# Selective scan over eight chunks: the B product of every second state moved to ScalarE, one C product on VectorE, and the order of stages set by times

### What does this kernel compute?

```python
x = x + attn_a(layernorm(x))          # a linear recurrence with 128 states, output 1024 wide
x = x + ffn(layernorm(x), w)          # ternary weight 1024x1024
x = x + attn_b(layernorm(x))          # below
x = x + ffn(layernorm(x), w)

# attn_b: D_INNER 2048, D_STATE 16
xc = silu(conv4(x_branch)); dt = sigmoid(...) * 0.099 + 0.001
def step(h, inp):
    dt_t, B_t, C_t, x_t = inp
    dA = jnp.exp(dt_t[:, :, None] * A[None])
    h = dA * h + (dt_t * x_t)[:, :, None] * B_t[:, None, :]
    y_t = jnp.sum(h * C_t[:, None, :], axis=-1)
    return (h, y_t)
y = (ys + x_conv * D_param) * silu(z_branch)
return y @ W_out
```

### What does the change do?

Other engines for B and C products, another way to write the order.

The kinds of the 16 states go from 6 B products on PE, 10 on POOL, and 4 C products on DVE, to 8 B products through ACT (kind A), 8 on POOL (G, R), and 1 C product on DVE (R); POOL has the other 15. For kind A, ACT scales the transposed v by B, a scalar on each partition of time, into `s_vb`, and PE transposes the result into the PSUM slot. The diagonals `s_db` are gone. The ring grows from five steps to six. The norm statistics leave DVE: l1, l3, l4 and two new stages go to POOL, l2 to ACT, and the Ln and Exp of ACT are replaced by a power on POOL. Constant scales replace small tiles. Every stage has a time in units of a step, and the order is their sort; the tables of offsets are new, so that nearly every stage of the front, post, pair and step stands elsewhere. The choice between the two shared PSUM banks goes by the stage that empties them.

```diff
-NW, NBB, NCB = 5, 3, 4
-KIND = "GRPGPRPGPRPGPGRG"
-BPE = [n for n in range(NST) if KIND[n] in "PQ"]
+NW, NBB, NCB, NVB = 6, 3, 4, 2
+KIND = "GAGAGAGAGAGAGARA"
+BACT = [n for n in range(NST) if KIND[n] == "A"]
 BPOOL = [n for n in range(NST) if KIND[n] in "GR"]
-CDVE = [n for n in range(NST) if KIND[n] in "QR"]
+CDVE = [n for n in range(NST) if KIND[n] == "R"]
...
+STEP = {'bB': 4.2, 'gb': 2.44, 'ab': 1.875, 'pb': 0.56, 'bC': 0.93, 'e': 0.945, 'c': 0.77, 'cc': 0.71, 'z': 1.515, 'zs': 2.715}
...
+def put(tl, key, *stages):
+    tl.extend((key, len(tl) + i, st) for i, st in enumerate(stages))
...
+def step_stages(tl, i, c, p, n, nch, o):
+
+    kind = KIND[n]
+    if kind in "GR":
+        put(tl, i - o["bB"], ("bB", c, p, n))
+        put(tl, i - o["gb"], ("gb", c, p, n))
+    else:
+        g = max(i - o["ab"], i - n - PAIR["dm"] + PAIR["dms"] + PAIR["ve"] + 0.01)
+        put(tl, g, ("ab", c, p, n, 0), ("ab", c, p, n, 1))
+        put(tl, max(i - o["pb"], g + 0.02), ("pb", c, p, n, 0), ("pb", c, p, n, 1))
+    put(tl, i - o["bC"], ("bC", c, p, n))
+    for jj in range(2):
+        put(tl, i - o["e"] + 0.32 * jj, ("e", c, p, n, jj))
+        put(tl, i + 0.5 * jj, ("s", c, p, n, jj))
+        if kind == "R":
+            put(tl, i + o["c"] + 0.5 * jj, ("c", c, p, n, jj))
+    if c + 1 < nch:
+        put(tl, i + o["cc"], ("cc", c, p, n))
+    if kind != "R":
+        put(tl, i + o["z"], ("z", c, p, n))
+    put(tl, i + o["zs"], ("zs", c, p, n))
...
+    return [st for _, _, st in sorted(tl)]
...
-                        pe.wait_ge(*after("ve", c, p, jj))
-                        pe.wait_ge(*after("db", c, BPE.index(n), 1))
+                        pe.wait_ge(*after("ab", c, p, n, 1))
                         if s >= 2:
                             pe.wait_ge(*after(*emptied(s - 2, jj)))
                         for tb in range(NB):
-                            last = pe.matmul(SLOT(s, jj)[:, 128 * tb:128 * (tb + 1)], s_vt[:, TC * jj + 128 * tb:TC * jj + 128 * (tb + 1)],
-                                             tile(s_db, BPE.index(n))[:, 128 * tb:128 * (tb + 1)], start=True, stop=True)
+                            last = pe.matmul(SLOT(s, jj)[:, 128 * tb:128 * (tb + 1)], VB(anum(c, p, n))[:, 256 * tb + 128 * jj:256 * tb + 128 * (jj + 1)],
+                                             s_ident[:, :], is_transpose=True, start=True, stop=True)
...
+                    elif k == "ab":
+
+                        _, c, p, n, q = st
+                        i = anum(c, p, n)
+                        act.wait_ge(*after("be", c))
+                        for jj in range(2):
+                            act.wait_ge(*after("ve", c, p, jj))
+                        if i >= NVB:
+                            act.wait_ge(*after("pb", *astep(i - NVB), 1))
                         for tb in (2 * q, 2 * q + 1):
-                            last = act.activation(s_db[:, TC * i + 128 * tb:TC * i + 128 * (tb + 1)], s_ident[:, :], AF.Copy,
-                                                  scale=s_bt[:, 32 * tb + BPE[i]:32 * tb + BPE[i] + 1])
+                            last = act.activation(VB(i)[:, 256 * tb:256 * (tb + 1)], s_vt[:, 256 * tb:256 * (tb + 1)], AF.Copy,
+                                                  scale=s_bts[c % 2][:, NST * tb + n:NST * tb + n + 1])
                         last.then_inc(sem[k], 1)
...
-                    elif k == "ln":
+                    elif k == "l2":
...
+                    elif k == "rs":
+                        _, c, w = st
+                        pool.wait_ge(*after("l5", c, w))
+                        pool.tensor_tensor(stat(w, 6), stat(w, 5), s_power[:, :], ALU.pow).then_inc(sem[k], 1)
```

More of the change, by code:

```diff
@@ L25 @@
 LN_EPS = 1e-5
-NW, NBB, NCB = 5, 3, 4
-KIND = "GRPGPRPGPRPGPGRG"
-BPE = [n for n in range(NST) if KIND[n] in "PQ"]
+NW, NBB, NCB, NVB = 6, 3, 4, 2
+KIND = "GAGAGAGAGAGAGARA"
+BACT = [n for n in range(NST) if KIND[n] == "A"]
 BPOOL = [n for n in range(NST) if KIND[n] in "GR"]
-CDVE = [n for n in range(NST) if KIND[n] in "QR"]
-def put(tl, slot, *stages):
-    tl.setdefault(slot, []).extend(stages)
-def ln_table(tl, c, w, sq0, step, t):
+CDVE = [n for n in range(NST) if KIND[n] == "R"]
+NORM = {'small': 0.05, 'app': 0.725, 'tp': 0.9, 'te': 1.0}
@@ new lines @@
+POST = {'t': 3.5, 'half': 8.25, 'oa': 2.0, 'ob': 1.0, 'lw': 6.5, 'sq': 4.5, 'lag': 3.5, 'fm': 0.25, 'ff': 1.25, 'yo': 2.5, 'rl': 90.0, 'or': 2.05}
+END = {'t': 3.5, 'half': 8.5, 'oa': 2.0, 'ob': 1.0, 'lw': 6.5, 'sq': 2.0, 'lag': 2.0, 'fm': 0.5, 'ff': 5.25, 'yo': 2.5, 'or': 2.0}
+PAIR = {'dd': 13.0, 'wz': 4.1, 'dm': 6.45, 'dms': 1.45, 'dh': 0.55, 'v': 1.75, 'vt': 3.9, 've': 4.2, 'zm': 7.0, 'zms': 1.95, 'zt': 0.5, 'g': 1.25,
+        'dx': 2.33, 'yg': 1.6, 'ygs': 0.1, 'yt': 2.6, 'ye': 2.85}
+STEP = {'bB': 4.2, 'gb': 2.44, 'ab': 1.875, 'pb': 0.56, 'bC': 0.93, 'e': 0.945, 'c': 0.77, 'cc': 0.71, 'z': 1.515, 'zs': 2.715}
@@ L48, in ln_table, with norm_stages @@
+def put(tl, key, *stages):
+    tl.extend((key, len(tl) + i, st) for i, st in enumerate(stages))
+def norm_stages(tl, c, w, t, step, lag):
     for b in range(NB):
         if w == "A":
-            put(tl, sq0 + step * b - 1, ("sm", c, w, b))
-        put(tl, sq0 + step * b, ("sq", c, w, b))
+            put(tl, t + step * b - 0.5, ("sm", c, w, b))
+        put(tl, t + step * b, ("sq", c, w, b))
+    t += step * (NB - 1) + NORM["small"]
     if w != "A":
-        put(tl, t - 1, ("l1", c, w))
+        put(tl, t, ("l1", c, w), ("l0", c, w))
@@ L54, in ln_table @@
     put(tl, t, ("l2", c, w))
[L55 to L58, removed]
+    put(tl, t + 0.1, ("l3", c, w), ("l5", c, w), ("rs", c, w), ("l4", c, w))
+    t += lag
     for b in range(NB):
[L60 to L66, removed]
+        put(tl, t + NORM["app"] * b, ("app", c, w, b))
+        put(tl, t + NORM["tp"] + NORM["app"] * b, ("tp", c, w, b))
+        put(tl, t + NORM["te"] + NORM["app"] * b, ("te", c, w, b))
@@ L68, in ffn_table, with ffn_stages @@
+    return t + NORM["te"] + NORM["app"] * (NB - 1)
+def ffn_stages(tl, c, w, t, step):
     for b in range(NB):
         for h in range(2):
[L70 to L75, removed]
-    for b in range(NB):
[L78 to L87, removed]
-    for b in range(NB):
[L89 to L92, removed]
@@ L95, in ffn_spread, with post_stages @@
-def ffn_spread(tl, c, w, t):
+            g = t + step * (2 * b + h)
+            put(tl, g, ("fm", c, w, b, h))
+            put(tl, g + FFN["fr"], ("fr", c, w, b, h))
+def post_stages(tl, c, t, o):
+    for h in range(2):
+        for b in range(NB):
+            g = t + o["half"] * h + o["oa"] * b
+            put(tl, g, ("oa", c, h, b))
+            put(tl, g + o["ob"], ("ob", c, h, b))
+            put(tl, g + o["or"], ("or", c, h, b))
+        for e in range(2):
+            put(tl, t + o["half"] * h + o["lw"] + e, ("lw", c, 2 + 2 * h + e))
+    e = norm_stages(tl, c, "D", t + o["half"] + o["sq"], o["oa"], o["lag"])
+    e += o["fm"]
+    ffn_stages(tl, c, "D", e, o["ff"])
+    for b in range(NB):
+        put(tl, e + o["ff"] * (2 * b + 1) + o["yo"], ("yo", c, b))
+    return e
@@ L97, in ffn_spread, with front_stages @@
+def front_stages(tl, c, t, o):
+    for b in range(NB):
+        put(tl, t + o["xi"] * b, ("xi", c, b))
+    if c:
+        for i in range(3):
+            put(tl, t + 0.5 * i, ("dq", c, i))
+    e = norm_stages(tl, c, "A", t + o["sqa"], o["xi"], o["lag"])
+    put(tl, e + o["xp"], ("xp", c))
+    put(tl, e + o["xp"] + o["xs"], ("xs", c))
+    put(tl, e + o["xp"] + o["xs"] + o["hab"], ("hab", c))
+    t = e + o["xp"] + o["xs"] + o["hab"] + o["ya"]
     for b in range(NB):
         for h in range(2):
-            g = t + 5 * (2 * b + h) // 2
@@ L100, in ffn_spread @@
-            put(tl, g, ("fm", c, w, b, h))
-            put(tl, g + 2, ("fr", c, w, b, h))
-def post_table(tl, c, t):
-    for h in range(2):
+            g = t + o["yas"] * (2 * b + h)
+            put(tl, g, ("ya", c, b, h))
+            put(tl, g + o["ra"], ("ra", c, b, h))
+    e = norm_stages(tl, c, "B", t + o["ra"] + o["yas"] + o["sqb"], 2 * o["yas"], o["lag"])
+    e += o["fm"]
+    ffn_stages(tl, c, "B", e, o["ff"])
+    for b in range(NB):
+        put(tl, e + o["ff"] * (2 * b + 1) + o["pk"], ("pk", c, b))
@@ new lines, in front_stages, with heavy_stages @@
+    return norm_stages(tl, c, "C", e + o["ff"] + FFN["fr"] + o["sqc"], 2 * o["ff"], o["lag"])
+def heavy_stages(tl, c, t, o):
+    for j in range(NJ):
+        s = t + o["j"] * j
+        put(tl, s - o["wx"], ("wx", c, j), ("dg", c, j))
+        put(tl, s, ("ix", c, j), ("hl", c, j))
+        put(tl, s + o["xb"], ("xb", c, j))
+        put(tl, s + o["cv"], ("ho", c, j), ("cv", c, j))
+        put(tl, s + o["ct"], ("ct", c, j))
+        put(tl, s + o["ct"] + 0.01, ("ci", c, j))
+        put(tl, s + o["xc"], ("xc", c, j))
+    t += o["j"] * (NJ - 1) + o["xc"] + o["xd"]
+    for j in range(NJ):
+        put(tl, t + o["xds"] * j, ("xd", c, j))
+    t += o["xds"] * (NJ - 1)
```

(167 more changed lines are left out.)

99 lines of the change are left out of this document (45 added, 54 removed).

### Where does the old version spend its time?

One profiled execution on the slowest core, in us unless ns is written; L12 is line 12 of the kernel. 1 busy time (PEld: TensorE's weight loads), 2 busy tenths in 40 slices (PEclk: granted clock), 3 DMA queues, 4 the chain that ended last, 5 costly groups with the idle time before them and its releaser, 6 DMA issues.

```text
span 4590.7 us, 90201 instructions; the slowest of 8 cores (4563.9 to 4590.7 us)
## 1 busy us (share of the span) xinstructions
PE 3484.2 (76%) x24354; PEld 2742.8 (60%) x24354; DVE 3416.4 (74%) x3766; ACT 2658.1 (58%) x4837; POOL 3352.3 (73%) x1681
## 2 busy tenths in 40 slices
PE   3166778777878778877888787887788778887776
PEld 2046656666666656656666665666666566566674
DVE  5038877778777877778777787778877787778883
ACT  3156666466655666556665656656665566655552
POOL 0238777777787777777778777877778777787993
PEclk8598999889999889998999899998899989988888
DMA  8835455544544455454654545445454545545452
GB/s 225 272 98 158 126 171 148 146 151 133 175 146 146 150 150 160 147 174 120 176 156 142 163 134 168 153 148 154 142 170 137 172 128 164 165 142 176 141 159 89
DMA packets 371284, 708.47 MB, mean 154 GB/s; under 512 B 41648, under 2 KB 79792, under 8 KB 363824
## 3 DMA queue, kind: packets, MB, share of 16 engines
q1 hardware_dynamic: 370800, 702.70, 51.1%
HBM read 649.85 MB, written 52.69 MB: 153 GB/s over the span
## 4 chain that ended last, share of the span: by engine, by line
PE 43%; issue 16%; DVE 13%; ACT 13%; POOL 7%; DMA 6%; DVEq 1%; ACTq 0%; SPq 0%; POOLq 0%
PE ps_y L863 11%; PE ps_s L838 9%; DVE s_ring L1235 5%; POOL s_ring L1093 3%; DVE s_ring L1245 3%; POOL s_ring L1085 3%; PE ps_a L773 2%; ACT s_xln L923 2%; PE ps_b L773 2%; PE ps_b L764 2%; PE ps_a L798 2%; PE ps_a L812 2%; PE ps_a L764 2%; PE ps_a L782 2%; PE ps_b L782 2%
## 5 line engine op out<-in xcount | busy, mean ns | idle before, releaser
L1093 POOL TENSOR_TENSOR s_ring<-s_ring 128x1024 f32<-128x1024 f32 x768 | 1809.2, 2363 | 883.6 <-ACT s_Hcar L1030 836.5
L1085 POOL TENSOR_TENSOR s_ring<-s_v,s_ring 128x1024 f32<-128x1024 f32 x640 | 1510.1, 2364 | 36.1 <-DVE s_v L1222 31.2
L1023 ACT ACTIVATE ps_s<-s_dt,s_Aneg 128x512 f32<-128x512 f32 x1280 | 864.8, 687 | 959.7 <-DVE s_ring L1245 944.8
L863 PE MATMUL ps_y<-s_ident,s_ring 128*128 128x128 f32 x8192 | 1176.1, 292 | 260.9 <-POOL s_ring L1093 258.3
L863 PEld LDWEIGHTS ps_y<-s_ident,s_ring 128*128 128x128 f32 x8192 | 1018.6, 152 | 357.9 <-issue 330.9
L1235 DVE TENSOR_TENSOR_SCAN s_ring<-ps_s,s_Hcar,s_ring 128x512 f32<-128x512 f32 x672 | 841.3, 1272 | 108.3 <-POOL s_ring L1085 107.7
L1235 DVE TENSOR_TENSOR_SCAN s_ring<-s_ring,s_Hcar,ps_s 128x512 f32<-128x512 f32 x672 | 842.9, 1266 | 65.5 <-PE ps_s L838 51.1
L838 PE MATMUL ps_s<-s_db,s_vt 128*128 128x128 f32 x6144 | 849.3, 290 | 48.6 <-DVE s_ring L1235 48.2
L838 PEld LDWEIGHTS ps_s<-s_db,s_vt 128*128 128x128 f32 x6144 | 807.1, 205 | 99.5 <-issue 75.8
L1235 DVE TENSOR_TENSOR_SCAN ps_s<-ps_s,s_Hcar,s_ring 128x512 f32<-128x512 f32 x448 | 557.4, 1276 | 37.0 <-POOL s_ring L1085 33.9
L1023 ACT ACTIVATE s_ring<-s_dt,s_Aneg 128x512 f32<-128x512 f32 x768 | 518.4, 714 | 4.0 <-PE ps_y L863 3.5
(11 more groups left out here) (182 smaller groups left out, 4539.1 us busy)
## 6 DMA issues: line engine op xcount, KB each, us to landing
s_ring<-bcr SPq DMA_DIRECT2D x1664, 256.0 KB, 4.0
s_w<-wlin_t SPq DMA_DIRECT2D x48, 1024.0 KB, 6.7
s_winx<-win_t SPq DMA_DIRECT2D x128, 256.0 KB, 4.1
s_winz<-win_t SPq DMA_DIRECT2D x128, 256.0 KB, 4.2
...
s_dg<-cdiag SPq DMA_DIRECT2D x128, 128.0 KB, 2.8
```

The lines of the kernel that those rows point to most:

```text
L863: last = pe.matmul(yblock(tb, jj), WT(s, jj)[:, 128 * tb:128 * (tb + 1)], s_ident[:, :], is_transpose=True, start=False, stop=(n == NST - ...
L1023: act.activation(to, tile(s_dt[p % 2], jj), AF.Exp, scale=s_Aneg[:, a:a + 1]).then_inc(sem[k], 1)
L1085: pool.tensor_tensor(W(s), pair(s_v[p % 2], 0), both(BB(bnum(c, p, n))), ALU.mult).then_inc(sem[k], 1)
L1093: pool.tensor_tensor(W(s), W(s), both(CB(s)), ALU.mult).then_inc(sem[k], 1)
```

### How fast was the old version?

| what | before |
|---|---|
| median of 3 runs, slowest core | 4597.05 us (4591.87 to 4693.15) |
| the profiled execution's own span | 4590.7 us |
| busy: PE, DVE, ACT, POOL | 3484.2, 3416.4, 2658.1, 3352.3 us |
| POOL's 128x1024 products | 768 C and 640 B, 2.36 us each |
| first and last B product of PE | 312.9 and 4495.0 us |
| exponentials waiting for DVE's C product, 1400 to 4400 us | 673.1 us, 319 times |
| C products of POOL waiting for ACT's column copy, same stretch | 619.4 us, 173 times |
| ScalarE table loads | 29 before the norms' Ln, 18 before `dh`, 10 before `zt`, 1283 ns each |

### What was predicted before the run?

The prediction took POOL and ACT as the limit, no longer DVE and PE: 3540/0.90 gives a 3930 us loop, and with about 310 us of start and 90 us of tail 4330 us, range 4170 to 4530.

### Faster or slower?

Run time went down by 7.6%.

The kernel after the change took 4269.45 us, the median of 5 runs (4224.74 to 4327.73). The kernel before took 4660.45 us in 5 runs of its own (4591.87 to 4707.98). The ratio of the undisturbed runs is 0.9237, with a 95% interval of 0.9161 to 0.9312: 7.6% faster.

The account below looks back on a forecast made before the run.

Parts of the forecast that it names:

- the pace was set by waits and not by a full engine: Between start-up and last chunk, of 1000 us PE works 789, DVE 792, POOL 767, ACT 623; in-order engines wait on each other.
- both waits: POOL's C products wait 884 us, mostly for ACT's column copy; ACT's exponentials wait 960 us, nearly all for DVE's C product.
- the 79% of PE and DVE: Starting use in the loop, from which the change must raise POOL and ACT to about 90%.
- 90% of its fullest engine: In the loop, use of POOL and ACT must rise from 79% to about 90%; 3540/0.90 is 3930 us.
- a forecast 3930: Loop time of 3540/0.90, to which about 310 us of start and 90 us of tail are added.
- the freed slots, the deeper ring and the finer placement: Removed slot wait, ring one step deeper and finer placement must together raise POOL's and ACT's use from 79% to about 90%.
- Its busy sums: Whole-kernel busy time after shifting work: DVE near 3160 us, PE near 3220, POOL near 3560 with norms, ACT near 3520.
- ScalarE would be as full as POOL: ACT ends near 3520 us: gains 2048 scalings, 1018 us; loses 64 us of diagonals and some 90 us of loads and norms.
- half-way: ACT's 128x256 scaling put at 497 ns, between 388 ns for 128x128 and 714 ns for a 128x512 exponential.
- Its strongest way to the other side: Full, in-order ACT delays small copies and exponentials behind 2 us scaling blocks; use stays near 80%, time 4825 us; slower 0.11.

### Why was the prediction right?

The forecast was 4330 us, range 4170 to 4530, faster by over 2% with a chance of 0.78. Measured: 4269.45 us, ratio 0.9237 (0.9161 to 0.9312).

**The main cause.** Before, every engine had room in the middle of the kernel (none over 81% busy), and the time went in waits between engines that work in order: POOL's C products stood 884 us, 837 of it for ScalarE's small column copies (for 242 of these the scan that fills the column wasn't done, for 516 the copy hadn't begun), and ScalarE's exponentials stood 960 us, 945 of it for DVE's C products, each of which holds a PSUM slot. After the change these are 194 and 75 us, and POOL works 89 to 91% of the middle where it worked 77%. It took the shift of work and the new order together:

| kernel | ratio to before |
|---|---|
| three C products from DVE to POOL, alone | 0.9703 |
| the whole shift of B and C products, alone, old order | 0.9778 |
| new order, constants and norms, old engines, ring of five | 0.9959 |
| new order and shift of work, ring of five | 0.9445 |
| the change, ring of six | 0.9237 |

The shift alone gives 2.2% and the new order without it 0.4%; together they give 5.5%, and the sixth step about 2.2% more (1.3 to 3.1%). With everything new but the order of before, the kernel took 4426.33 us in its one undisturbed run, 164 us over the change. The granted clock is not the cause of the main outcome: lines through time against clock over all cores of all runs give at 0.90 some 4590 us before and 4247 us after (an estimate), a ratio of 0.925.

**What the prediction said, step by step.**

- It said that the pace was set by waits and not by a full engine, and named both waits. This was shown twice. With three C products moved from DVE to POOL and nothing else, POOL's busy time rose by 440 us and the kernel took 0.9703 of the time. And in the new kernel with four C products on DVE again, POOL had 434 us less to do and the undisturbed cores still took 4250.8 to 4279.4 us against 4199.8 to 4221.1 us. It read the 79% of PE and DVE as the use of the engines that would be full afterwards; POOL's was 77% and ScalarE's 62%.
- It said that the loop would reach 90% of its fullest engine. POOL shows 905.18 and 887.55 of 1000 us. The loop came out at 3875 us for a forecast 3930, the start at 297 for 310 and the tail at 87 for 90. The 90% was an assumption that came true, not a derivation: the forecast credited the freed slots, the deeper ring and the finer placement as one. The runs price them apart, and they don't add up singly. How much the whole shift pays depends on the order: under the old one POOL then waits 514 us for column copies and PE 320 us for the scalings.
- Its busy sums: POOL 3560 us forecast, 3576.6 measured; PE 3220 and 3252.5; DVE 3160 and 3092.8. These held.
- It said that ScalarE would be as full as POOL, 3520 us. That step failed: 3233.6 us. One scaling of 128x256 took 496 ns, as estimated (497, which is the value a third of the way between 388 and 714 ns, where 256 columns lie, and not half-way, as the forecast wrote). But four stand back to back and overlap, so 2048 of them kept the engine busy for 868 us and not 1018. And the scales and biases that became constants shortened five kinds of activation, 476 us to 407 us by their groups. These two make 219 of the 286 us. The rest is the same overlap between other neighbours: the durations of all of ScalarE's instructions add up to 291 us more than its busy time before and 509 us more after, 218 us of added overlap, of which the scalings are 148. So POOL alone is full, with ScalarE at 82% in the middle. Whether this is why the time came out 60 us under the forecast is not shown. The Trainium skill, "ScalarE: Activation LUTs", section "What ACT_TABLE_LOAD costs", states 186 ns + 0.833 ns a column for an activation with constants, some 93 ns more for each scale or bias read from a tile, and an overlap of some 93 ns between neighbours. An estimate by it is 492 ns for 128x256 with one such scale, and 4 x 492 - 3 x 93 = 1689 ns for four in a row. The trace agrees, with 496 ns each and 1.69 us for four. It differs for an activation of 128x512 from PSUM to PSUM with one bias from a tile, which took 647 ns, where an estimate by the same figures is 706 ns; the measured one holds here.
- Its strongest way to the other side was ScalarE delaying its small copies behind the scalings. The mechanism exists. In the kernel before with the shift of work alone (0.9778) POOL stood 514 us and PE 320 us behind ScalarE, and for 122 of POOL's 514 us the column was ready and ScalarE was at work on scalings. How much of the time that kernel lost by it isn't shown: its granted clock was lower too, 0.89 against 0.905. The new order removes the waits: with only the old order put back into the kernel after, POOL stood 409 us for the copies and PE 347 us for the scalings on an undisturbed core, and with the new order 163 and 54 us. The prediction had the danger but not that the change's new order was its cure.

**What stays open.** Moving the three C products takes their hold off the PSUM slots and 222 us of work off DVE at once; the runs don't tell the two apart. The trace says that both play a part: ScalarE's wait for DVE's C product fell from 945 to 242 us, and of POOL's wait for the column copies the part in which the scan itself wasn't done fell from 242 to 70 us. The sixth ring step was priced (about 2.2%) only together with the earlier place of the B product that it allows. The norm statistics off DVE, the removal of 57 table loads (73 us of ScalarE's time) and the constants were not tried one by one; together with the ring of six they make the difference of about 81 us between the shift alone (4507.49 us, median) and the old order with all else new (4426.33 us). And the new order's times were set for the new kinds, so its 0.4% with the old kinds doesn't say what an order made for those would give. Why the granted clock is 0.89 to 0.90 in the two kernels that pair ScalarE's scalings with the old order, and up to 0.924 in the kernel after, stays open.
